# First batch of a cross-attention kernel: keys of the first unit's second pair placed by transfers within SBUF

### What does this kernel compute?

```python
# x: (8, 512, 256); ctx: (8, 1601, 256); 16 heads of 16 columns
q_ = (x @ Wq + bq).reshape(b, 512, 16, 16)
k_ = (ctx @ Wk + bk).reshape(b, 1601, 16, 16)
v_ = (ctx @ Wv + bv).reshape(b, 1601, 16, 16)
scores = jnp.einsum('bqhd,bkhd->bhqk', q_, k_) / np.sqrt(16)
attn = softmax(scores, axis=-1)
out = jnp.einsum('bhqk,bkhd->bqhd', attn, v_).reshape(b, 512, 256)
z = x + out @ Wo + bo
result = (z - mean(z)) / sqrt(var(z) + 1e-5) * ln_g + ln_b
```

### What does the change do?

The four gk items go. Unit 0's second pair takes its keys from the result of pk 0 by six transfers within SBUF (two heads, three runs), behind the high and low parts that are made there anyway. The repeated weights are made for one pair only. In the stage ahead, each of the first 4 items behind the first keys (before: 8) is preceded by 2 maxima and every later one by 4. The keys of pk 1 are taken as those of pk 0 were: ScalarE writes both the high part and the whole, and GpSimd subtracts in four pieces. The loads of the second batch are issued earlier, and 32 more transposes into an otherwise unused bank stand behind four of the first items.

```diff
-BY_ACT = ("pq", "pk", "gk", "pv", "n")
-SOON, MAXIMA_SOON, MAXIMA_LATER = 2 * KPIECES, 2, 4
+BY_ACT = ("pq", "pk", "pv", "n")
+SOON, MAXIMA_SOON, MAXIMA_LATER = KPIECES, 2, 4
+WARM_BEHIND = {("pq", 0, HALVES - 1): 12, ("fk", 0, 0): 4, ("fk", 0, 1): 4, ("fk", 0, 2): 12}
...
-        later = ([("pk", 0, 0, j) for j in range(KPIECES)] + [("gk", 0, j) for j in range(KPIECES)]
+        later = ([("pk", 0, 0, j) for j in range(KPIECES)]
                  + [("pv", 0, j) for j in range(VPIECES)] + [("pk", 0, 1, j) for j in range(KPIECES)])
...
-        self.bias_at = self.at["gk", 0, 0]
+        self.bias_at = self.at["pv", 0, 0]
...
+        FIRST_RUNS_K = [(HI, 0), (HI, HD), (LO, 2 * HD)]
+        FIRST_DMAS_K = 2 * len(FIRST_RUNS_K)
...
             store_first_q()
-            sp.wait_ge(first_k_low, KPIECES)
+            sp.wait_ge(first_lo, 3)
+            sp.wait_ge(rest_lo, KPIECES - 2)
+            load_x(1)
+            load_ctx(1)
+            for part, to in FIRST_RUNS_K:
+                if part == HI:
+                    sp.wait_ge(first_k_high, KPIECES)
+                else:
+                    sp.wait_ge(first_k_low, KPIECES)
+                for i in range(2):
+                    src = slice((PAIRS + i) * HD, (PAIRS + i + 1) * HD)
+                    rows = slice(TILE * i + to, TILE * i + to + HD)
+                    sp.dma_start(keys[0][rows, 1, :].bitcast(F32),
+                                 (high_f32 if part == HI else whole[:, :])[src, :]).then_inc(pair_placed, 16)
             store_first_k()
-            sp.wait_ge(first_lo, 1)
-            load_x(1)
 
             sp.wait_ge(dve_took, took(plan.at["fk", 0, KPIECES - 1]))
-            sp.wait_ge(pair_low, 2 * KPIECES)
+            sp.wait_ge(pair_placed, 16 * FIRST_DMAS_K)
...
             load_v(0, 1)
-            sp.wait_ge(first_lo, 3)
-            sp.wait_ge(rest_lo, KPIECES - 2)
-            load_ctx(1)
...
-            for j in range(KPIECES):
-                cols = slice(KFIRST[j], KFIRST[j] + KWIDE[j])
-                pool.wait_ge(act_took, took(plan.at["gk", 0, j]))
-                for i in range(2):
-                    rows = slice(TILE * i + 2 * HD, TILE * (i + 1))
...
-                    pool.tensor_tensor(keys[0][rows, 1, cols], pair_whole[rows, cols],
-                                       keys[0][rows, 1, cols].bitcast(F32), ALU.subtract).then_inc(pair_low, 1)
...
             split_x(1)
-            pool.wait_ge(act_took, took(plan.at["pk", 0, 1, KPIECES - 1]))
-            split_projection(0, KP, k_high[1], k_split[1])
+            for j in range(KPIECES):
+                cols = slice(KFIRST[j], KFIRST[j] + KWIDE[j])
+                pool.wait_ge(act_took, took(plan.at["pk", 0, 1, j]))
+                pool.tensor_tensor(whole[:, cols].bitcast(F32R), whole[:, cols], high_f32[:, cols], ALU.subtract
+                                   ).then_inc(second_k_low, 1)
+            pool.wait_ge(second_k_low, KPIECES)
             store_k(0, 1)
...
-                if it[0] in ("fk", "gk") or it[:3] == ("pk", 0, 0):
+                if it[0] in ("fk", "pk"):
                     take_first(n)
...
                         elif (t, c, i) == (0, 0, 0):
-                            pe.wait_ge(pair_low, 2 * KPIECES)
+                            pe.wait_ge(pair_placed, 16 * FIRST_DMAS_K)
...
-            for _ in range(WARM_UP):
-                pe.transpose(ring[RING - 1][:, 0:P], ident[:, :], ident[:, :])
+            def warm(count):
+                for _ in range(count):
+                    pe.transpose(s_bank[0][:, 0:P], ident[:, :], ident[:, :])
+
+            warm(WARM_UP)
             for n in plan.first:
                 item(n)
+                warm(WARM_BEHIND.get(plan.items[n], 0))
```

More of the change, by code:

```diff
@@ L262, in xattn_kernel @@
         q_whole0, q_high0 = o_flat[:, 0:2 * QUERIES], o_flat[:, 2 * QUERIES:4 * QUERIES]
-        pair_whole = flat[:, 2048:2048 + KP]
         last_keys = keys[GROUPS - 1][:, :, :].rearrange("p a k -> p (a k)")
-        wk_rows = [over(last_keys, part * HALVES * PAIRS * P, HALVES, PAIRS, P) for part in (HI, LO)]
+        wk_rows = [over(last_keys, part * HALVES * P, HALVES, P) for part in (HI, LO)]
         bv_wide = over(vals[GROUPS - 1][:, :, :, :].rearrange("p t h w -> p (t h w)"), 0, HALVES, P)
@@ L309, in xattn_kernel @@
         rows_lo = sem("rows_lo")
-        pair_high = sem("pair_high")
-        pair_low = sem("pair_low")
+        pair_placed = sem("pair_placed")
         first_q_placed = [sem(f"first_q_placed{p}") for p in range(PAIRS)]
@@ L328, in xattn_kernel @@
         first_k_low = sem("first_k_low")
+        second_k_low = sem("second_k_low")
         q_written = [sem(f"q_written{m}") for m in range(HALVES)]
@@ L633, in _ @@
                                    ).then_inc(first_k_low, 1)
-            for j in range(KPIECES):
-                cols = slice(KFIRST[j], KFIRST[j] + KWIDE[j])
-                pool.wait_ge(act_took, took(plan.at["gk", 0, j]))
-                for i in range(2):
-                    rows = slice(TILE * i + 2 * HD, TILE * (i + 1))
[L639 to L642, removed]
-                    pool.tensor_tensor(keys[0][rows, 1, cols], pair_whole[rows, cols],
-                                       keys[0][rows, 1, cols].bitcast(F32), ALU.subtract).then_inc(pair_low, 1)
-            pool.wait_ge(pair_low, 2 * KPIECES)
+            pool.wait_ge(dve_took, took(plan.at["fk", 0, KPIECES - 1]))
             pool.memset(keys[GROUPS - 1][:, :, :].bitcast(F32), 1.0).then_inc(keys_ones[GROUPS - 1], 1)
@@ L666, in _ @@
                     pool.wait_ge(act_took, took(plan.at["pk", n, m, KPIECES - 1]))
-                    split_projection(b + m, KP, k_high[m], k_split[m])
+                    split_projection(b, KP, k_high[m], k_split[m])
                     store_k(n, m)
@@ L689, in _ @@
             for h in range(HALVES):
-                act.activation(wk_rows[HI][:, h, :, :].rearrange("p a (i r d) -> p (a i) r d", i=2, r=4),
-                               wparts[HI][:, 1, h, 0:GROUP * HD].bitcast(F32).rearrange("p (a d) -> p a d", d=HD)
-                               .unsqueeze(2).to_broadcast([P, GROUP, 4, HD]), ACT.Copy).then_inc(rows_hi, 1)
+                act.activation(wk_rows[HI][:, h, :].rearrange("p (i r d) -> p i r d", i=2, r=4),
+                               wparts[HI][:, 1, h, 0:2 * HD].bitcast(F32).rearrange("p (a d) -> p a d", d=HD)
+                               .unsqueeze(2).to_broadcast([P, 2, 4, HD]), ACT.Copy).then_inc(rows_hi, 1)
             def ctx_high(j):
@@ L716, in take_first @@
                                    ).then_inc(first_k_made, 1)
[L717 to L721, removed]
                 else:
                     m = it[2]
+                    if m and j == 0:
+                        act.wait_ge(first_k_written, 16 * KQ_STORES)
                     act.activation(high[:, cols], bank[:, 0:KWIDE[j]], ACT.Identity, bias=bk_col[:, m:m + 1]
@@ L743, in take @@
                     _, b, m, j = it
-                    if j == 0 and b and m == 0:
+                    if j == 0 and m == 0:
                         for i in range(HALVES):
                             act.wait_ge(q_written[i], 16 * KQ_STORES * b)
-                    elif j == 0 and b:
+                    elif j == 0:
                         act.wait_ge(k_written[0], 16 * KQ_STORES * b)
-                    elif j == 0:
-                        act.wait_ge(first_k_written, 16 * KQ_STORES)
                     act.activation(whole[:, KFIRST[j]:KFIRST[j] + KWIDE[j]], bank[:, 0:KWIDE[j]], ACT.Identity,
@@ L793, in _ @@
             act.wait_ge(wv_low, 1)
-            act.wait_ge(pair_low, 2 * KPIECES)
             def exps(s, h):
@@ L863, in _ @@
             for h in range(HALVES):
-                dve.tensor_copy(wk_rows[LO][:, h, :, :].rearrange("p a (i r d) -> p (a i) r d", i=2, r=4),
-                                wparts[LO][:, 1, h, 0:GROUP * HD].bitcast(F32).rearrange("p (a d) -> p a d", d=HD)
-                                .unsqueeze(2).to_broadcast([P, GROUP, 4, HD])).then_inc(rows_lo, 1)
+                dve.tensor_copy(wk_rows[LO][:, h, :].rearrange("p (i r d) -> p i r d", i=2, r=4),
+                                wparts[LO][:, 1, h, 0:2 * HD].bitcast(F32).rearrange("p (a d) -> p a d", d=HD)
+                                .unsqueeze(2).to_broadcast([P, 2, 4, HD])).then_inc(rows_lo, 1)
             dve.wait_ge(columns_loaded, 16)
@@ L1097, in item @@
                                        ctxT[px][:, k, cols], start=(k_mm == 0), stop=(k_mm == len(terms) - 1))
-                elif it[0] in ("fk", "gk"):
+                elif it[0] == "fk":
                     j = it[2]
-                    p = 0 if it[0] == "fk" else 1
                     pe.wait_ge(rows_hi, HALVES)
@@ L1108, in item @@
                     for k_mm, (k, (pw, px)) in enumerate(terms):
-                        mm = pe.matmul(bank[:, 0:KWIDE[j]], wk_rows[pw][:, k, p, :], ctxT[px][:, k, cols],
```

(1 more changed line is left out.)

### Where does the old version spend its time?

The page is one execution under the profiler, slowest core; times in us unless marked ns, Lnnn a source line. Parts: engine busy times, 40 slices in busy tenths (PEclk is TensorE's granted clock), DMA queues, the critical chain, the costliest instruction groups (busy, mean ns, idle before and its releaser), DMA issues.

```text
span 1294.3 us, 22787 instructions
## 1 busy us (share of the span) xinstructions
PE 1257.8 (97%) x8604; PEld 599.4 (46%) x8604; DVE 1087.6 (84%) x1972; ACT 980.7 (76%) x1890; POOL 421.1 (33%) x349
## 2 busy tenths in 40 slices
PE   8997999999999999999999999999999999999987
PEld 6643444445544454444544445444544445444323
DVE  6796888998898978898789988889788988899942
ACT  4355778777787778777787777877788778877885
POOL 5662203633063420825017240453307241021301
PEclk8998999999999999999999999999999999999999
DMA  5666373923737255542828337372464516362100
GB/s 157 166 184 135 92 151 96 182 83 89 153 88 158 84 113 140 112 106 84 153 99 157 115 77 162 83 160 87 99 168 83 118 34 133 119 135 34 34 2 17
DMA packets 49333, 143.66 MB, mean 111 GB/s; under 512 B 13604, under 2 KB 16164, under 8 KB 49220
## 3 DMA queue, kind: packets, MB, share of 16 engines
q1 hardware_dynamic: 34248, 101.94, 35.1%
q0 software_dynamic: 14832, 40.27, 12.3%
q10 hardware_dynamic: 144, 0.00, 0.0%
HBM read 87.84 MB, written 53.35 MB: 109 GB/s over the span
## 4 chain that ended last, share of the span: by engine, by line
PE 87%; DVE 5%; ACT 4%; issue 2%; DMA 1%; POOL 1%; SPq 0%; POOLq 0%; DVEq 0%; ACTq 0%
PE psum L1192 29%; PE psum L1158 27%; PE psum L1064 9%; PE psum L1119 6%; PE psum L1096 6%; DVE mx L913 4%; PE psum L1139 2%; PE psum L1071 2%; PE psum L1085 2%; ACT probs L802 2%; ACT probs L811 2%; PE psum L1126 1%; DMA kparts<-whole 1%; DMA qrys<-qparts 1%; PE psum L1109 1%
## 5 line engine op out<-in xcount | busy, mean ns | idle before, releaser
L913 DVE TENSOR_REDUCE mx<-psum 128x1 f32<-128x512 f32 x1536 | 971.2, 684 | 132.3 <-PE psum L1064 131.9
L802 ACT ACTIVATE probs<-psum 128x512 f32<-128x512 f32 (+1 forms) x1592 | 838.1, 599 | 194.1 <-PE psum L1158 194.1
L1158 PE MATMUL psum<-qrys,keys 50*128 50x512 f32 (+1 forms) x1592 | 549.4, 437 | 5.9 <-ACT probs L802 5.0
L1064 PE MATMUL psum<-keys,qrys 48*128 48x512 f32 x1536 | 530.3, 440 | 10.1 <-DMA qrys<-qparts 5.9
L1158 PEld LDWEIGHTS psum<-qrys,keys 50*128 50x128 f32 (+1 forms) x1592 | 253.6, 182 | 413.9 <-ACT probs L802 377.3
L1192 PE MATMUL psum<-probs,vals 128*17 128x512 f32 (+1 forms) x3328 | 439.0, 599 | 3.5 <-ACT probs L811 1.0
L1064 PEld LDWEIGHTS psum<-keys,qrys 48*128 48x128 f32 x1536 | 242.9, 186 | 30.7 <-issue 9.5
L585 POOL TENSOR_TENSOR high<-whole,zero 128x1604 fp32r<-128x1604 f32 (+1 forms) x22 | 56.1, 2552 | 492.0 <-ACT whole L752 460.4
L1192 PEld LDWEIGHTS psum<-probs,vals 128*17 128x17 f32 (+1 forms) x3328 | 55.2, 95 | 135.9 <-issue 107.5
L614 POOL TENSOR_TENSOR rstd<-mv,eps 128x1 f32<-128x1 f32 x32 | 6.6, 205 | 287.7 <-DVE mv L964 215.4
L1096 PE MATMUL psum<-ctxT,wparts 128*128 128x402 f32 (+1 forms) x384 | 88.4, 366 | 4.0 <-DVE negT L946 3.7
(11 more groups left out here) (103 smaller groups left out, 624.6 us busy)
## 6 DMA issues: line engine op xcount, KB each, us to landing
keys<-kparts SPq DMA_DIRECT2D x62, 401.0 KB, 8.9
vunits<-v_stage SPq DMA_DIRECT2D x8, 1768.0 KB, 6.0
vals<-vunits SPq DMA_DIRECT2D x32, 442.0 KB, 4.9
keys<-kparts SPq DMA_DIRECT2D x62, 200.5 KB, 7.1
kparts<-high POOLq DMA_DIRECT2D x15, 802.0 KB, 8.2
kparts<-whole POOLq DMA_DIRECT2D x15, 802.0 KB, 10.1
ctx_in<-in_ctxT SPq DMA_DIRECT2D x7, 1604.0 KB, 6.8
qrys<-qparts SPq DMA_DIRECT2D x62, 128.0 KB, 9.0
```

The source lines that it names most:

```text
L802: act.activation(probs[0:rows, s % PBUFS, h * BANK:(h + 1) * BANK], s_bank[n % SBANKS][0:rows, :], ACT.Exp, scale=SCALE).then_inc(probs_re ...
L913: dve.tensor_reduce(mx[u % 2][:, i, p, t, c:c + 1], bank, AX.X, ALU.max).then_inc(dve_took, 1)
L1064: mm = pe.matmul(bank, qrys[g][rows, p, t * P:(t + 1) * P], keys[g][rows, p, c * BANK:(c + 1) * BANK], start=True, stop=True)
L1158: pe.matmul(s_bank[n % SBANKS][0:w, :], keys[g][rows, p, kt * P:kt * P + w], qrys[g][rows, p, :], start=True, stop=True).then_inc(scores_r ...
```

### What were the times without the change?

| what | value |
|---|---|
| median of 3 runs | 1294.67 us (1294.46 to 1296.0) |
| the profiled execution | 1296.1 us, its span 1294.3 us |
| TensorE busy | 1257.8 us (97%) |
| VectorE, ScalarE, GpSimd busy | 1087.6 (84%), 980.7 (76%), 421.1 us (33%) |
| chain that ended last, by engine | TensorE 87%, VectorE 5%, ScalarE 4%, issue 2%, DMA 1% |
| GpSimd, split of a projection, high pass (L585) and low pass (L588) of 1604 columns | 2.86 and 3.61 us, the first ones |
| DMA kparts<-whole, the store behind it, in the chain | 10.12 us |
| granted TensorE clock, mean of the span | 0.989 |

### Did it help?

New time over old: 1.0171, so slower.

The changed kernel takes 1319.11 us (median of 4 runs, 1317.81 to 1323.39) against 1294.63 us: a ratio of 1.0171, interval 1.0136 to 1.0207. It is slower by some 24.5 us. The profiled execution took 1323.39 us with a span of 1321.4 us.

A forecast was written before the change was run, and what follows sets the result against it. TensorE, busy for 97% of the span with a chain of waits mostly its own work, was taken as the bound. The terms -5.4 - 1 + 4 - 8.4 = -10.8 us gave 1283.9 us, range 1277 to 1290.

The forecast's parts named there:

- The maxima that ran among them are only moved.: Stage ahead of the first scores: maxima among the four gk items leaving TensorE are only moved; no cost given.
- A new wait of some 4 us for the first shift: Before the first scores: 7.6 us of covering work falls to about 3.5 us, so TensorE stalls some 4 us.
- Unit 2's late keys, 5.9 us of wait and a slow clock behind it: At unit 2: keys come about 4.7 us sooner after their projection, so stall and slow clock vanish, 8.4 us gained.
- The four projections, 5.4 us, against 5.3 us of added transposes: Stage ahead: four gk items save 5.4 us; transposes cost 5.3 us, about 2.5 us of it filling a wait.
- the sum counted 1 us: Early key pieces: added transposes keep the clock up, about 4 us back; counted together as 1 us gained.
- the 6.4 us counted for the whole stage: Stage ahead of the first scores: 5.4 us from the gk items and 1 us from transposes and clock.
- Time gained or lost in the first 110 us reaches the end almost whole: First 110 us: TensorE time gained or lost there should reach the kernel's end almost whole.
- The rival of a late load queue behind the six transfers: Second pair's maxima and later loads wait on queued transfers, some 8 us plus slow clock: 1299 us; slower given 0.06.

### Why was the prediction wrong?

The prediction was 1283.9 us, 1277 to 1290, and faster; the kernel takes 1319.11 us, a ratio of 1.0171. The main cause is the schedule, not the transfers: with the four key projections gone, the stage ahead of the first scores takes 60 maxima and no longer 64 (a maximum here is one bank of scores that TensorE makes and VectorE reduces), and that shortfall is carried through all units. Setting the lead constant of the changed kernel from 8 to 12, which restores the 64 and touches nothing else, brought it to 1300.51 us (1.0024); the kernel before with only its schedule cut to 60 went from 1296.24 to 1313.68 us (1.0135).

- **"The maxima that ran among them are only moved." This is the step that failed.** The number of maxima is the same, but four of them cross the start of the scores. The prediction knew of these four, as a reason why unit 2's keys would be used later, and put no cost on them. From there on each unit's turn of maxima stands four maxima later against the scores that need it. The runs showed a cost of 17.4 us (in the kernel before) and 18.6 us (in the changed one), and the traces show it in three places. The first shift is less covered: the kernel before with 60 ahead waited 2.15 us for it, with 31 us at half clock behind, where it had not waited with 64, and in the changed kernel the wait was 10.69 us with 60 and 7.8 us with 64. In the changed kernel the first scores of the second unit waited 2.27 us for their shift, and TensorE then worked for 17 us at half clock (0.52 granted from 130 to 147 us); with 64 ahead this wait is gone. And in each later batch the turn is awaited ahead of two items instead of one, 0.5 us each: the changed kernel falls behind by another 8.3 us from unit 2 to 1176 us, the kernel before with 60 ahead by 8.4 us, the changed kernel with 64 ahead by 0.4 us. Of the 8.3 us the added waits for the turn are 3.8 us and added short waits for ScalarE 1.7 us; the rest is not placed.
- **A new wait of some 4 us for the first shift: the mechanism was right, the size was not.** It was 10.69 us, with 22 us at half clock behind it that had no term in the sum. Only 3.6 us of work (66.91 to 70.48 us) covers the shift, as the prediction said (3.5 us), and the rest is a collision that it did not see: the faster making of the second half's keys lets GpSimd issue its two stores of 802 KB at 71.1 us, during the issue of the shift, where before they came at 80.4 us. With the stores held until the shift had landed, and still 60 ahead, the wait was 3.13 us, about the size foretold. In time the hold is worth 7.0 us once 64 maxima stand ahead (1300.51 to 1293.5 us); with 60 ahead its effect on the time was within the noise (1316.04 us). Putting the shift ahead of the load of values in its own queue did not help (a wait of 9.81 us), so that queue is not what held it up. The Trainium skill, page "DMA: Bandwidth & Descriptors", section "Issuing engines are not separate DMA queues", says that transfers issued from the scalar, sync and GpSimd engines end up on the same 16 DMA engines and interleave; the trace agrees, with 8.3 us from the last issue to the first scores beside GpSimd's stores and 1.3 us with the stores held.
- **Unit 2's late keys, 5.9 us of wait and a slow clock behind it: right.** That wait is gone from the trace of the changed kernel. The stores of these keys are issued 3.9 us after the start of the last piece of their projection (67.25 to 71.12 us) against 8.9 us before (71.45 to 80.39 us), 5.1 us sooner where 4.7 were foretold.
- **The four projections, 5.4 us, against 5.3 us of added transposes: the sizes were nearly right, the gain did not arrive.** The transposes took 4.1 us, and the granted clock from 15 to 30 us is 1.00 where it was 0.66. Yet the fourth piece of the projection for the keys of units 0 and 1 starts at 31.13 us against 31.37 us before: hardly anything was gained up to there, where the sum counted 1 us. And with 64 maxima ahead and the stores held, TensorE came to the first scores at 73.25 us (74.22 less a wait of 0.97), against 72.76 us before, so that of the 6.4 us counted for the whole stage nothing was left.
- **Time gained or lost in the first 110 us reaches the end almost whole: right, against the forecast.** The 9.8 us lost by unit 1's shift at 121 us and the 19.3 us lost by unit 2's at 166 us are still there at the end.
- **The rival of a late load queue behind the six transfers** was named with 1299 us and is not the main cause: in the changed kernel's profile TensorE waited 1.33 us for the placed keys, at 44.90 us, with one projection of values at 2.93 instead of 1.69 us behind it, and in the kernel with 64 ahead and the stores held it did not wait for them. What may be a smaller form of it is in that kernel: the loads for unit 1 are issued at 51.9 us, where they were at 48.3 us before, TensorE waits 2.05 us for them at 64 us, and from 65 to 92 us the clock is 0.51.

With both faults mended (lead 12, and the stores held until the shift has landed) the change is worth 1293.5 against 1296.24 us (0.9979, 0.9959 to 0.9998), not the 10.8 us of the forecast. That the wait of 2.05 us and the slow stretch behind it hold the remainder is read from the trace (one piece of the projection of keys took 2.37 us there instead of 1.36 us); no run took them away, so it stays open.

### What carries over to other kernels?

Where a schedule deals out work "so many per item", taking items away also changes how far one stream is ahead of the other when the main loop starts, and that offset may last to the end: count it before and after, and restore it first. When a step is made faster, ask what it will issue sooner, and which small transfer on the critical path will be in flight at that moment.

### What was unexpected of the hardware?

The work that needed four transfers of 4 KB from SyncE's queue began 8.3 us behind their last issue while two stores of 802 KB ran from GpSimd's queue, and 1.3 us behind it with those held back.

A short wait was dear. After waits of 2.0 to 2.7 us the granted clock was about half, 1.2 of 2.4 GHz, for 16 to 31 us, though TensorE is counted as busy for nearly all of it (30.37 of 31 us in the kernel before with 60 ahead, where a wait of 2.15 us ended at 72.6 us). In the changed kernel with 64 ahead and the stores held, two more waits of 0.97 us fell into that time. Other waits of that size cost less: the one of 2.45 us that ended at 17.0 us in the kernel before was followed by some 10 us of slow clock (0.69, 0.50 and 0.78 granted in the three stretches of 5 us from 15 us on). The Trainium skill, page "TensorE: Matmul & The Clock Gate", section "Part 1: The HAM clock gate", says that the default state is throttled and that activity releases the throttle; the trace agrees that the clock falls behind a wait, and it shows that work counted as busy did not bring it back for up to 31 us.
